# Layer 0 of group 4 behind the first columns, and neighbour sums copied and turned in quarters

### Which function is being tuned?

```python
def _L0_gnn_ref(node_feats, adj_matrix, w_self, w_neigh):
    adj_f = adj_matrix.astype(node_feats.dtype)
    s = adj_f @ node_feats[:, 0]
    has_neigh = jnp.sum(adj_matrix, axis=1) > 0
    s = jnp.where(has_neigh, s, jnp.zeros_like(s))
    neigh_term = s[:, None] * jnp.sum(w_neigh, axis=1)[None, :]
    return jax.nn.relu(node_feats @ w_self.T + neigh_term)

def _L1_gnn_ref(x, adj, W_self, b_self, W_nb, b_nb, W_comb, b_comb):
    mask = (adj > 0).astype(x.dtype)
    deg = jnp.sum(mask, axis=1, keepdims=True)
    agg = mask @ x / jnp.maximum(deg, 1.0)
    self_f = x @ W_self + b_self
    nb_f = agg @ W_nb + b_nb
    combined = jnp.concatenate([self_f, nb_f], axis=-1)
    return jax.nn.relu(combined @ W_comb + b_comb)

x = _layernorm(x + _L0_gnn_ref(x, adj, ...), axis=-1)      # x: 4096 x 256 float32
x = _layernorm(x + _L1_gnn_ref(x, adj, ...), axis=-1)      # adj: 4096 x 4096 int32, 0 or 1
```

### Which lines change?

Layer 0 of group 4 moves from between the sums of group 0 to behind group 0's columns, ahead of groups 5 and 6; its copy by VectorE moves behind VectorE's chain of group 0, and the copies of groups 5 and 6 both lie behind layer 1 of group 0. Group 5's products go to the `acc0` banks, group 6's to the `work` banks. The two turns of x for group 4 and the steps for the weights' maxima and bias take other places between the sums. The copy of the sums is four copies of 128 columns with a semaphore step each, each turn waits for its own quarter, and the columns are written to bank T instead of S. ScalarE takes the high part of x1 behind earlier chunks in groups 2 to 4.

```diff
-TURN_BEHIND = {1: [2, 3], 2: [4], 3: [5], 4: [6], 5: [7], 8: [8, 9]}
-PRODUCT_BEHIND = {1: [2], 2: [3], 3: [4], 4: [5], 5: [6], 6: [7], 9: [8], 10: [9]}
-FOLD_AT, MAXIMA_AT, BIAS_AT = 7, 9, 11
-
-LATER = {0: (5, 6), 1: (7,)}
+TURN_BEHIND = {1: [2, 3], 2: [4], 3: [5], 4: [6], 5: [7], 8: [8], 9: [9]}
+PRODUCT_BEHIND = {1: [2], 2: [3], 3: [4], 4: [5], 5: [6], 6: [7]}
+FOLD_AT, MAXIMA_AT, BIAS_AT = 7, 10, 12
+
+LATER = {0: (4, 5, 6), 1: (7,)}
...
-SPLIT_BEHIND = {0: (9, 12, 14), 1: (10, 13, 15), 2: (12, 15, 15), 3: (13, 15, 15), 4: (15, 15, 15), 5: (15, 15, 15),
+SPLIT_BEHIND = {0: (9, 12, 14), 1: (10, 13, 15), 2: (11, 14, 15), 3: (12, 15, 15), 4: (13, 15, 15), 5: (15, 15, 15),
...
-        L0_BANK = {g: acc0 if g == 6 else [L4, L5] for g in range(GROUPS)}
+        L0_BANK = {g: {5: acc0, 6: work}.get(g, [L4, L5]) for g in range(GROUPS)}
...
             def degrees(g):
                 dve.wait_ge(S["s_ready"], g + 1)
-                nc.vector.tensor_copy(srow[:, :], Sb[:, :]).then_inc(S["srow_ready"], 1)
+                for k in range(TPG):
+                    nc.vector.tensor_copy(srow[:, k * P:(k + 1) * P], Sb[:, k * P:(k + 1) * P]
+                                          ).then_inc(S["srow_ready"], 1)
                 dve.wait_ge(S["comb_ready"], g + 1)
-                nc.vector.tensor_copy(sdeg[:, :], Sb[:, 0:2 * TPG]).then_inc(S["comb_taken"], 1)
+                nc.vector.tensor_copy(sdeg[:, :], L1_BANK[1][:, 0:2 * TPG]).then_inc(S["comb_taken"], 1)
...
-            take_l0(4, 0)
             dve.wait_ge(S["wparts_ready"], 2)
...
-            take_l0(4, 1)
             dve.wait_ge(S["wprod_ready"], 4)
...
-                if g == 6:
+                if g == 5:
 
                     pe.wait_ge(S["biasb_ready"], 1)
+                elif g == 6:
+
+                    pe.wait_ge(S["xT_taken"], 2 * EARLY)
...
             def columns(g):
-                pe.wait_ge(S["srow_ready"], g + 1)
                 if g == 0:
                     pe.wait_ge(S["comb_in"], 16)
                 for k in range(TPG):
-                    last = mm(Sb[:, 2 * k:2 * k + 2], srow[:, k * P:(k + 1) * P], comb[:, :], start=True, stop=True)
+                    pe.wait_ge(S["srow_ready"], g * TPG + k + 1)
+                    last = mm(L1_BANK[1][:, 2 * k:2 * k + 2], srow[:, k * P:(k + 1) * P], comb[:, :], start=True, stop=True)
                 last.then_inc(S["comb_ready"], 1)
...
                     if j == 0:
 
-                        pe.wait_ge(S["l0_taken"], 2 * 6 + 2)
+                        pe.wait_ge(S["l0_taken"], 2 * 5 + 2)
...
                 if g == 1:
-                    pe.wait_ge(S["xT_taken"], 2 * EARLY)
+
+                    pe.wait_ge(S["l0_taken"], 2 * 6 + 2)
```

### Where does the old version spend its time?

How to read it: one execution, slowest core, us unless ns; L and a number is a source line. 1 busy time by engine, 2 the same in 40 slices (tenths; PEclk the granted TensorE clock), 3 DMA queues, 4 the chain that set the end, 5 groups by cost and what they waited for, 6 DMA issues and landing times.

```text
span 369.9 us, 6939 instructions
## 1 busy us (share of the span) xinstructions
PE 348.7 (94%) x2822; PEld 275.0 (74%) x2822; DVE 202.2 (55%) x732; ACT 165.5 (45%) x205; POOL 12.5 (3%) x24
## 2 busy tenths in 40 slices
PE   2999888899999999989999999999999999999993
PEld 1766665586766867876887688768896888888882
DVE  3335776774755835705822580158004999660875
ACT  2335875959878746575365666110011223310200
POOL 8000000000000000000000110000000000000000
PEclk9999989899999999999999999999999999999999
DMA  8999997999998948984997496000000021201010
GB/s 272 408 400 409 410 408 286 364 413 353 393 408 309 365 144 267 371 299 169 341 282 294 151 367 223 2 2 2 2 0 2 16 100 58 113 2 58 23 64 28
DMA packets 23455, 79.31 MB, mean 214 GB/s; under 512 B 2704, under 2 KB 3360, under 8 KB 23424
## 3 DMA queue, kind: packets, MB, share of 16 engines
q1 hardware_dynamic: 21456, 72.16, 52.5%
q0 software_dynamic: 1968, 6.71, 4.9%
HBM read 74.67 MB, written 4.19 MB: 213 GB/s over the span
## 4 chain that ended last, share of the span: by engine, by line
PE 81%; DVE 7%; DMA 7%; ACT 4%; issue 1%; SPq 0%; DVEq 0%
PE work L675 34%; PE acc L675 9%; PE L L611 8%; PE L L726 7%; PE L L675 6%; DMA arena<-adjT_dram 5%; ACT mask L232 3%; PE T L726 2%; PE S L675 2%; PE T L675 2%; DVE mask L424 2%; PE S L668 2%; DMA w<-w0T_dram 2%; PE S L657 2%; DVE srow L314 1%; PE T L711 1%
## 5 line engine op out<-in xcount | busy, mean ns | idle before, releaser
L675 PE MATMUL work<-yhl,mask 128*128 128x256 f16 x1312 | 147.0, 273 | 0.0
L675 PEld LDWEIGHTS work<-yhl,mask 128*128 128x128 fp8e4 x1312 | 128.4, 98 | 16.4
L232 ACT ACTIVATE mask<-arena 128x1024 fp8e4<-128x1024 int32 x95 | 97.8, 1053 | 47.0 <-DMA arena<-adjT_dram 47.0
L675 PE MATMUL acc<-yhl,mask 128*128 128x256 f16 x384 | 46.2, 279 | 1.0 <-DVE yhl L309 1.0
L675 PEld LDWEIGHTS acc<-yhl,mask 128*128 128x128 fp8e4 x384 | 37.9, 101 | 8.7 <-issue 2.5
L403 DVE TENSOR_TENSOR x1T_lo<-T,x1T_hi 128x512 f16<-128x512 f32 x8 | 5.5, 691 | 66.0 <-ACT x1T_hi L238 66.0
L232 ACT ACTIVATE mask<-mask 128x1024 fp8e4<-128x1024 int32 x33 | 33.9, 1054 | 8.9 <-DMA mask<-adjT_dram 8.9
L276 ACT ACTIVATE mask<-mask,shift,rstd 128x256 f32<-128x256 f32 x20 | 10.4, 589 | 39.0 <-DVE shift L561 39.0
L238 ACT CAST x1T_hi<-T 128x512 f16<-128x512 f32 x8 | 4.7, 583 | 49.8 <-PE T L711 49.8
L611 PE MATMUL L<-w,x0T 128*128 128x256 f32 x80 | 21.5, 418 | 3.5 <-DVE x0T L303 2.3
L410 DVE SCALAR_TENSOR_TENSOR yhl<-L,yhl 128x256 f16<-128x256 f32 x24 | 10.2, 424 | 24.4 <-ACT yhl L244 24.4
(11 more groups left out here) (136 smaller groups left out, 360.8 us busy)
## 6 DMA issues: line engine op xcount, KB each, us to landing
arena<-adjT_dram SPq DMA_DIRECT2D x95, 512.0 KB, 6.3
mask<-adjT_dram SPq DMA_DIRECT2D x33, 512.0 KB, 7.8
mask<-xtile_dram POOLq DMA_DIRECT2D x7, 512.0 KB, 9.0
out_dram<-mask SPq DMA_DIRECT2D x10, 256.0 KB, 2.0
mask<-xT_dram POOLq DMA_DIRECT2D x3, 512.0 KB, 22.3
mask<-xtile_dram SPq DMA_DIRECT2D x1, 512.0 KB, 4.3
mask<-wc_dram POOLq DMA_DIRECT2D x1, 512.0 KB, 14.8
out_dram<-spare SPq DMA_DIRECT2D x2, 256.0 KB, 2.0
```

The costliest lines, as they stand in the source:

```text
L232: nc.scalar.activation(mask8[:, o:o + CT * IW], stage[slot_of(n)], ACT.Sign, saturate=False).then_inc(S["mask_ready"], 1)
L675: last = mm(dst, mask8[:, o:o + P], yhl[:, (2 * j + part) * D:(2 * j + part + 1) * D], start=(clear and part == 0), stop=(stop and part == ...
```

### How long did it take before?

| | |
|---|---|
| median of 3 runs | 372.04 us (369.56 to 372.07) |
| the profiled execution's own time | 371.67 us |
| its span | 369.9 us |
| its mean granted clock | 0.988 |
| TensorE matmul busy | 348.7 us (94%) |
| VectorE busy | 202.2 us (55%) |
| ScalarE busy | 165.5 us (45%) |
| TensorE waits for VectorE's `srow` at L668 | 2.1 us in 7 waits, longest 1.0 |

### Faster or slower?

New time over old: 0.9896, so faster.

The changed kernel takes 366.44 us (median of 4 runs, 365.51 to 369.41) against 371.92 us before (4 runs, 369.56 to 372.07): ratio 0.9896, 95% interval 0.9855 to 0.9937. In a second series it took 366.32 us (6 runs) against 371.65 us (11 runs), ratio 0.9858, interval 0.9833 to 0.9883. It is faster by 1.0 to 1.5% (the medians of the first four runs each give 0.985, the recorded ratio 0.9896); 371.0 us had been forecast. Two runs of the kernel before in the experiments, at 374.4 and 376.5 us, count as disturbed: they stay in its median and are left out of ratios and mean clocks.

What follows compares the result with a forecast made beforehand. TensorE, busy 94% of the span, sets the end, so only its idle time and clock can give anything. Terms: -0.75 + 0.8 - 1.1, about -1 us, so 371.0 us, range 368.3 to 372.8.

Steps and rivals of the forecast that it cites:

- The step on the columns of groups 2 to 7: Ahead of the columns of groups 2 to 7: TensorE's short waits for them are gained, 1.1 us at most.
- 0.5 to 1 us around group 0's chain: Around group 0's columns: TensorE ends the sums some 4 us earlier, idles about 1.3 us; net 0.5 to 1 us gained.
- a loss of 0.8 us in group 1: Group 1's columns: VectorE's copy of the sums begins 1.28 us later, so TensorE loses about 0.8 us.
- The forecast's strongest way to the other side: Group 1: the later copy costs its whole 1.3 us, lengthens the dip at 69 us by 1 us; time 373 us.
- I expect both dips again: Clock at 0.63 from 50.0 to 54.6 us and 0.83 from 69 to 79 us, 1.7 us each, expected to stay.

### Why was the prediction wrong?

**The main cause is one that it had sized at less than half.** The changed kernel is faster by 5.5 us (366.44 against 371.92) because the neighbour sums are copied and turned in quarters and because ScalarE casts x1's high part one or two chunks earlier in groups 2 to 4. With these two and layer 0 left where it was, the kernel took 365.89 us against 371.65; the changed kernel beside it took 366.32. The quarters alone gave 368.03 against 371.35 us, ScalarE's order alone 370.08, and the new order of layer 0 alone 372.44. In the timelines the two causes stand for 2.4 and 1.35 us, and a part of the rest is the clock.

**The step on the columns of groups 2 to 7 failed in size.** It said that they gain their short waits, 1.1 us at most, from a table in which TensorE waits six times up to 0.2 us for the copy of the sums. The starts of the instructions say otherwise: from row 0's first tile to the columns there were 1.23 us before and 0.88 after, with the 0.05 us behind them 0.40 us in each of six groups, 2.4 us. In the profile's rows the idle time ahead of an instruction counts from the end of the matmul before, and that end is modelled (1.05 us for eight matmuls that hold TensorE for about 0.88, as the start of the next shows when nothing waits). So a wait of 0.35 us was shown as 0.18. The weight loads' own row had 0.46 us of idle time at the same place. The mechanism was right: VectorE's copy begins about 0.5 us into row 0's tile, and the columns now start 0.40 us after it does, without a wait, in place of 0.74.

**The line of ScalarE's order was left out of the sum.** The forecast did not price it, though a wait of 1.2 us for x1T_lo stood in TensorE's waits after 72 us. In group 4 ScalarE took two more chunks of the adjacency, each behind a DMA, before the cast that TensorE was waiting for; with the cast earlier the distance from the turn to layer 1 fell from 3.53 to 2.18 us, and the line alone was worth 1.3 us. It is worth more with the quarters than without: with the quarters alone the wait in group 4 grew to 1.85 us, because TensorE came earlier and ScalarE was held by its chunks. That is 0.7 of the 1.2 us by which the two together (5.8 us) exceed their sum (3.3 and 1.3); the rest is within the intervals.

**The new order of layer 0 was sized rightly in group 1 and too high ahead of it, and is the part without effect.** The forecast gave it and the first quarter copy 0.5 to 1 us around group 0's chain and a loss of 0.8 us in group 1. TensorE's idle time ahead of group 0's columns was 1.94 us, where 1.3 had been forecast. From the fold of the weights at 34 us to the second half of group 0's turn of x1, the order and the quarters together took 25.30 us against 25.53 before, with the clock falling once in both executions: 0.2 us gained. In group 1 the columns followed row 0's first tile after 1.94 us in place of 1.14, which is the loss of 0.8 us. Alone the order costs 1.1 us (ratio 1.004, interval 1.0005 to 1.0075); in the changed kernel 0.4 us. What it gives is that VectorE's chain no longer bounds group 0: where the clock stayed up behind group 0's columns and the old order was kept, TensorE waited 1.28 us in the turn of x1 for VectorE's copies of layer 0 and 0.80 us in layer 1's products, and in the changed kernel it does neither. A wait of 0.47 us in group 1's turn is no mark of the order: it stands in the kernel with the quarters alone too, and only in executions that kept the clock up in group 1.

The forecast's strongest way to the other side was that the later copy in group 1 lengthens the fall of the clock there, at 373 us. This happened in part: of four executions traced with the new order two had no such stretch, and two, the order alone and the order with the quarters, had one that cost 3.4 us. Of four without the order one had none and three had one of 1.7 us. Eight executions are too few to call it the order's doing.

**"I expect both dips again" failed as a statement about the kernel.** The profile before had a granted clock of 0.50 (1.2 GHz, half of 2.4) from 51 to 54 us and from 72 to 74 us, worth 1.7 us each, and the profile after had neither, with more idle time ahead of both. But these come and go from execution to execution: the unaltered changed kernel showed the first of them when it was profiled again, the same program with ScalarE's old line showed both, and the kernel before with only ScalarE's line changed showed the second alone. The clock that was kept is thus no gain to be booked in full. Means over runs say how much of it there is: (1 - clock) x span is 3.4 us over 29 runs of the kernel before and 4.1 us over 11 others, 3.1 and 2.5 us over 4 and 6 runs of the changed one. Weighted, that is 3.6 against 2.7 us, a difference of about 0.8 us; within the second series it is 1.7 us. Not all of this is time lost: in each of the eight traced executions 0.2 to 1.7 us of it lie in the last microseconds of the span, where the clock falls after TensorE's last product and slows no product (before: 0.54 of full clock from 368 to 369.9 us, with the last product over at 363.7), and among runs of one and the same kernel the time rose by only 0.5 us for each us of it (a straight line through 95 runs, with a level for each kernel). So some 0.4 to 0.8 us of the 5.5, an estimate, are clock. The page "TensorE: Matmul & The Clock Gate" of the Trainium skill (section "Part 1: The HAM clock gate") says of the rise of the clock at a kernel's start that it differs from run to run of one kernel. The executions here show such differences in mid-kernel, where the same program gets different stretches; of these the sentence of the page says nothing. Whether the quarters lower the chance of such a stretch stays open: the runs of the quarters alone had a mean clock of 0.995, those with the new order as well 0.991, and 10 runs of each are few.

**The range was too narrow** on the fast side (368.3), because nothing in it allowed for more than the 1.1 us of short waits or for ScalarE's line; that clock was kept as well is a smaller part, and not foreseen.

### What carries over to other kernels?

Measure a handoff between engines from start to start, against the same pair of instructions where nothing waits, rather than from the idle time that a row gives; behind pipelined matmuls that was 0.18 us for a wait of 0.35. Where a small result goes from TensorE through VectorE and back, hand it over in pieces, with the product of the first piece written elsewhere than where the later pieces are still read from (the one arrangement that was run): 0.40 us each time, here six times. And price every line of a diff: here one cast taken one or two chunks earlier, on an engine that was 45% busy, was worth 1.3 us, more than the move of 16 products (3.6 us of TensorE's work) to a place where VectorE was still behind.

### What did the runs show of the hardware?

Four copies of 128 columns out of PSUM took 0.89 us together against 0.68 us for one of 512, so that the cuts cost VectorE 0.2 us and TensorE could start on the first piece 0.33 us after the first copy's start in group 1, where it was waiting for it (0.44 us in group 0).

Up to TensorE's last product, a stretch at half clock was seen at two places only, around the small column products of groups 0 and 1 and the idle time ahead of them (before: 1.03 us idle ahead of 48.49 us; 1.00 us ahead of 69.16 us; in the two long stretches the clock fell within the idle time itself, and the eight column products took 1.87 us instead of 1.05), but idle times of 1.94 and 0.89 us at the same places were followed by none in one execution and by one in another. A stretch cost 1.7 us of clock, and 3.4 us in two executions with the new order. Its full cost was seen only where TensorE alone set the pace: 16 products of layer 0 took 5.39 instead of 3.70 us, yet with the old order of layer 0 the first row-0 tile began at 69.16 us with it and at 68.66 us without it, because VectorE's chain was nearly as late.

The columns went to bank T, while the later quarters of the sums were still read from bank S. The page "PSUM — Partial Sum Buffer" of the Trainium skill (section "PSUM bank collisions raise a hardware error") says that one engine must not write a bank while another reads it in the same 32 partitions, whatever the address. No run here shows it; quarters with the columns in the bank of the sums were not tried.
